# Attention units in another order on all engines, output projection per 8 heads

### Which function is being tuned?

```python
def attn_layer(x, Wqkv, qs, ksc, Wo):          # x: 16 x 128 x 128, 16 heads of 64
    q, k, v = split(x @ Wqkv)
    q = q / max(norm(q), 1e-12) * qs           # the same for k with ksc
    q = q * cos * scale + rotate_half(q) * sin * scale
    k = k * cos / scale + rotate_half(k) * sin / scale
    out = local_attention(q, k, v)             # windows of 32, each sees the one before
    return out @ Wo

for i in range(6):
    x = attn_layer(shift_tokens(x), Wqkv[i], q_scale[i], k_scale[i], Wo[i]) + x
    x = ffn_layer(shift_tokens(x), ...) + x
```

### What does the change do?

In each step TensorE now starts with the output transpose of unit k-3, does both q/k projections of unit k one after the other, writes the masks of unit k-1, and only then transposes. The weighted values of unit k-2 go ahead of the similarities of unit k-1. The output projection runs in every step over the 8 heads of its unit, at the end of the step, and behind the transpose of x in odd steps; VectorE adds a residual in every step. On VectorE the weighting of unit k-2 goes ahead of the row maximum of unit k-1, and the subtraction of the maximum goes last. ScalarE takes the exponentials a step later, takes the transposed x ahead of v, and does the guard: a Relu with bias -1e-24 and a bias in the logarithm in place of the VectorE maximum. GpSimd scales ahead of the low part of x.

```diff
--- before.py
+++ after.py
@@ -160,7 +160,7 @@
         xTl = sb("xTl", [P, 2, P], F32R)
         xTf = sb("xTf", [P, 2, P])
         lnbias = sb("lnbias", [P, 1])
-        tiny = sb("tiny", [P, 2, 2 * HQ])
+        guard = sb("guard", [P, 2])
         mx = sb("mx", [P, 2, HQ])
         pr = sb("pr", [P, 2, HQ, P])
         pT = sb("pT", [P, 2, HQ, P])
@@ -426,7 +426,7 @@
                 return at.vwn * (16 * NVW) + (self.l * (16 * NVW * UNITS // 2) + (1 - back) * 16 * NVW)
 
             def all_y(self):
-                return self.bbase + (B + UCREDIT)
+                return self.base + (UNITS + UCREDIT)
 
 
         @block.sync
@@ -678,10 +678,10 @@
                         at = Unit(i, k)
                         add(at, 0, u_rota, u_sca, u_adda)
                         add(at, 1, u_rotb, u_scb, u_addb)
+                        scale(at, 0, u_adda, u_ta_ps, u_sca)
+                        scale(at, 1, u_addb, u_tb_ps, u_scb)
                         if at.half == 1:
                             xT_low(at.bpair, ly.nx(at, 2))
-                        scale(at, 0, u_adda, u_ta_ps, u_sca)
-                        scale(at, 1, u_addb, u_tb_ps, u_scb)
 
                 sc = qks_all[:, bass.ds(l, 1), :, :].rearrange("p o a d -> p (o a) d")
                 for c in range(2):
@@ -718,12 +718,13 @@
         @block.vector
         def _(dve):
             dve.memset(v1[:, :, D:D + 1], 1.0).then_inc(dve_const, 1)
-            dve.memset(tiny[:], 1e-24).then_inc(dve_const, 1)
+            dve.memset(guard[:, 0:1], -1e-24)
+            dve.memset(guard[:, 1:2], 1e-24 * 2.0 ** 16).then_inc(dve_const, 1)
             dve.memset(kz2[:], 0.0).then_inc(dve_const, 1)
             dve.memset(x[:, B:XN, :], 0.0).then_inc(dve_const, 1)
             dve.memset(lnbias[:], float(np.log(2.0 ** 8))).then_inc(dve_const, 1)
             start_with_credit(dve, ["kz_done", "mx_done", "sub_done", "den_done", "rden_done"],
-                              ["u_rota", "u_rotb", "u_ssq_raw", "u_ssq", "u_mx", "u_sub", "u_rden", "u_o", "u_y"])
+                              ["u_rota", "u_rotb", "u_ssq_raw", "u_mx", "u_sub", "u_rden", "u_o", "u_y"])
             dve.sem_inc(f_z, 1)
             dve.sem_inc(f_x, GROUPS)
             def norm_stats(count, src, eps):
@@ -940,16 +941,14 @@
                     if ab == 1:
                         ins.then_inc(u_ssq_raw, 1)
 
-                def guard(at):
-
-                    dve.wait_ge(u_ssq_raw, ly.n(at))
-                    dve.tensor_tensor(ssq[:, :, :], ssq[:, :, :], tiny[:, :, :], ALU.max).then_inc(u_ssq, 1)
-
-                def softmax_front(at):
+                def row_max3(at):
 
                     dve.wait_ge(u_s_ps, ly.n(at))
                     dve.wait_ge(u_sub, ly.n(at, 1))
                     dve.tensor_reduce(mx[:, :, :], S3, AX.X, ALU.max).then_inc(u_mx, 1)
+
+                def less_max3(at):
+
                     dve.wait_ge(u_mx, ly.n(at))
                     dve.wait_ge(u_pT_ps, ly.n(at, 2))
                     dve.tensor_tensor(pr[:, at.half, :, :].rearrange("p r (e j) -> p e r j", e=2), S3,
@@ -968,25 +967,26 @@
                                       ALU.mult).then_inc(u_o, 1)
 
                 def residual_wo(at):
-                    dve.wait_ge(u_y_ps, ly.nb(at))
+                    dve.wait_ge(u_y_ps, ly.n(at))
                     xb = x[:, bass.ds(at.batch, 1), :].rearrange("p o d -> p (o d)")
                     dve.tensor_tensor(xb, xb, TB_[:, 0:D], ALU.add).then_inc(u_y, 1)
 
                 def body(i, k, live):
                     if live(0):
                         at = Unit(i, k)
-                        dve.wait_ge(u_ln, ly.n(at, 1))
                         rotate(at, 0, QKB[at.half], u_sqa, u_adda, u_rota)
+                        dve.wait_ge(u_ssq, ly.n(at, 1))
                         square_sums(at, 0)
                         rotate(at, 1, QKB[1 - at.half], u_sqb, u_addb, u_rotb)
                         square_sums(at, 1)
-                        guard(at)
-                    if live(3) and Unit(i, k - 3).half == 1:
+                    if live(2):
+                        weigh(Unit(i, k - 2))
+                    if live(1):
+                        row_max3(Unit(i, k - 1))
+                    if live(3):
                         residual_wo(Unit(i, k - 3))
                     if live(1):
-                        softmax_front(Unit(i, k - 1))
-                    if live(2):
-                        weigh(Unit(i, k - 2))
+                        less_max3(Unit(i, k - 1))
 
                 unit_steps(dve, body, 3)
 
@@ -1064,7 +1064,7 @@
         @block.scalar
         def _(act):
             start_with_credit(act, ["y_out", "qT_done", "exp_done", "sum_done", "pT_done", "v_done", "oT_done"],
-                              ["u_sqa", "u_sqb", "u_ln", "u_rn", "u_qkTa", "u_qkTb", "u_exp", "u_pT", "u_v", "u_oT"])
+                              ["u_sqa", "u_sqb", "u_ssq", "u_ln", "u_rn", "u_qkTa", "u_qkTb", "u_exp", "u_pT", "u_v", "u_oT"])
             act.sem_inc(f_xT, 1)
             act.wait_ge(ld_first, 16 * N_LD_FIRST)
             act.wait_ge(dve_const, 5)
@@ -1223,7 +1223,7 @@
 
                 def take_oT(at):
                     act.wait_ge(u_oT_ps, ly.n(at))
-                    act.wait_ge(u_y_ps, ly.nb(at, 1))
+                    act.wait_ge(u_y_ps, ly.n(at, 2))
                     act.activation(oT[:, 0, at.half * PAIRS:(at.half + 1) * PAIRS, :],
                                    PT3.rearrange("p (j t) -> p j t", t=P), ACT.Copy).then_inc(u_oT, 1)
 
@@ -1246,9 +1246,12 @@
 
                 def inverse_norm(at):
 
+                    act.wait_ge(u_ssq_raw, ly.n(at))
+                    act.wait_ge(u_rn, ly.n(at, 1))
+                    act.activation(lnr[:, :, :], ssq[:, :, :], ACT.Relu, bias=guard[:, 0:1]).then_inc(u_ssq, 1)
                     act.wait_ge(u_ssq, ly.n(at))
-                    act.wait_ge(u_rn, ly.n(at, 1))
-                    act.activation(lnr[:, :, :], ssq[:, :, :], ACT.Ln, scale=2.0 ** 16).then_inc(u_ln, 1)
+                    act.activation(lnr[:, :, :], lnr[:, :, :], ACT.Ln, scale=2.0 ** 16, bias=guard[:, 1:2]
+                                   ).then_inc(u_ln, 1)
                     act.wait_ge(u_ln, ly.n(at))
                     act.wait_ge(u_scb, ly.n(at, 1))
                     act.activation(rn[:, :, :], lnr[:, :, :], ACT.Exp, scale=-0.5, bias=lnbias[:, 0:1]
@@ -1260,25 +1263,25 @@
 
                 def body(i, k, live):
                     at = Unit(i, k)
-                    if live(0):
-                        squares(at, 0, QKB[at.half], u_qka_ps, u_sqa)
-                    if live(1):
-                        take_T(Unit(i, k - 1), 0, u_ta_ps, u_qkTa)
                     if live(3):
                         take_oT(Unit(i, k - 3))
                     if live(0):
+                        squares(at, 0, QKB[at.half], u_qka_ps, u_sqa)
+                    if live(2):
+                        exps3(Unit(i, k - 2))
+                    if live(0):
                         squares(at, 1, QKB[1 - at.half], u_qkb_ps, u_sqb)
                     if live(1):
-                        take_T(Unit(i, k - 1), 1, u_tb_ps, u_qkTb)
+                        take_T(Unit(i, k - 1), 0, u_ta_ps, u_qkTa)
                     if live(2):
                         take_pT3(Unit(i, k - 2))
+                    if live(1):
+                        take_T(Unit(i, k - 1), 1, u_tb_ps, u_qkTb)
                     if live(0):
-                        take_v3(at)
                         if at.half == 1:
                             take_xT3(at.bpair, TB_[:, 0:P], ly.nx(at, 2))
+                        take_v3(at)
                         inverse_norm(at)
-                    if live(1):
-                        exps3(Unit(i, k - 1))
 
                 def front(g):
 
@@ -1287,7 +1290,7 @@
 
                 def front_ahead(k):
                     if k == 0:
-                        act.wait_ge(u_y, ly.nb(Unit(0, 2 * G - 1)))
+                        act.wait_ge(u_y, ly.n(Unit(0, HALVES * G - 1)))
                         front(0)
 
 
@@ -1575,12 +1578,15 @@
                 def transpose_x3(slot, ps):
                     pe.transpose(ps, xin3[:, slot, :], ident[:, :]).then_inc(x3_ps, 1)
 
-                def sims3(at):
+                def mask3(at):
 
                     pe.wait_ge(u_sub, ly.n(at, 1))
                     for e in range(2):
                         pe.matmul(bank[3 + e][:, 0:PAIRS * 2 * WINDOW], ident_bf[:, :],
                                   mask_bf[:, :, :].rearrange("p r j -> p (r j)"), start=True, stop=False)
+
+                def sims3(at):
+
                     pe.wait_ge(u_qkTb, ly.n(at))
                     pe.sem_inc(pe_go, 1)
                     for r in range(PAIRS):
@@ -1626,43 +1632,44 @@
 
                 def project_wo(at):
                     pe.wait_ge(u_oT, ly.n(at))
-                    for j in range(INNER // P):
+                    pe.wait_ge(u_y, ly.n(at, 1))
```

(37 more changed lines are left out.)

### What did one profiled run look like?

One profiled execution on the slowest core, in us unless ns is written; L12 is line 12 of the kernel. 1 busy time (PEld: TensorE's weight loads), 2 busy tenths in 40 slices (PEclk: granted clock), 3 DMA queues, 4 the chain that ended last, 5 costly groups with the idle time before them and its releaser, 6 DMA issues.

```text
span 2418.6 us, 90807 instructions
## 1 busy us (share of the span) xinstructions
PE 1994.2 (82%) x35138; PEld 1613.7 (67%) x35138; DVE 1712.5 (71%) x3131; ACT 1280.0 (53%) x2982; POOL 1139.1 (47%) x1094
## 2 busy tenths in 40 slices
PE   5799993699976999868999669997689996799975
PEld 3588882577754777656777557776467775577754
DVE  5444446688855888657888558886588885588866
ACT  1255552566633666536666236664366662466642
POOL 1011113566624666436666246663366662566632
PEclk8799996899988999988999879998899997899987
DMA  4000000222211222203222022222032220222210
GB/s 139 5 5 5 4 4 0 76 68 66 66 35 54 65 66 66 56 13 84 67 66 65 24 59 67 66 66 55 21 80 66 66 65 15 68 66 66 66 47 21
DMA packets 169604, 124.49 MB, mean 51 GB/s; under 512 B 56169, under 2 KB 166182, under 8 KB 169254
## 3 DMA queue, kind: packets, MB, share of 16 engines
q1 hardware_dynamic: 169510, 123.05, 19.6%
HBM read 25.38 MB, written 1.05 MB: 11 GB/s over the span
## 4 chain that ended last, share of the span: by engine, by line
PE 42%; issue 27%; POOL 17%; DVE 5%; ACT 3%; POOLq 1%; DMA 1%; SPq 0%; ACTq 0%; DVEq 0%
POOL ra L657 8%; PE psum L1630 6%; DVE rt L933 4%; PE psum L1572 4%; POOL qks L665 4%; PE psum L1547 4%; PE psum L1615 3%; PE psum L1549 3%; PE psum L1591 3%; PE psum L1548 3%; PE psum L1496 2%; PE psum L1503 2%; ACT sq L1216 2%; PE psum L1623 2%; POOL xTl L673 2%
## 5 line engine op out<-in xcount | busy, mean ns | idle before, releaser
L657 POOL TENSOR_TENSOR ra<-rt 128x512 f32<-128x512 f32 x384 | 493.0, 1284 | 434.0 <-DVE rt L933 434.0
L933 DVE TENSOR_TENSOR rt<-psum,rot_tab 128x1024 f32<-128x1024 f32 x384 | 469.6, 1223 | 155.1 <-ACT sq L1216 155.1
L665 POOL TENSOR_TENSOR qks<-ra,rn 128x512 f32<-128x512 f32 x384 | 393.1, 1045 | 94.3 <-ACT rn L1254 94.2
L1547 PE MATMUL psum<-wh,xTh 128*128 128x512 f32 x576 | 286.5, 497 | 25.0 <-POOL xTl L673 15.8
L1572 PE MATMUL psum<-ident,qks 128*128 128x128 f32 x1536 | 238.8, 279 | 66.5 <-POOL qks L665 63.6
L1572 PEld LDWEIGHTS psum<-ident,qks 128*128 128x128 f32 x1536 | 185.1, 142 | 151.8 <-issue 75.4
L1259 ACT ACTIVATE pr<-pr 128x512 f32<-128x512 f32 x192 | 121.1, 631 | 289.3 <-DVE pr L955 289.3
L938 DVE TENSOR_REDUCE ssq<-sq 128x8 f32<-128x512 f32 x384 | 259.6, 676 | 0.0
L1216 ACT ACTIVATE sq<-psum 128x512 f32<-128x512 f32 x384 | 227.3, 592 | 30.6 <-PE psum L1549 25.8
L1221 ACT ACTIVATE qkT<-psum 128x512 f32<-128x512 f32 x384 | 228.2, 594 | 15.6 <-PE psum L1572 14.6
L1549 PE MATMUL psum<-wh,xTl 128*128 128x512 f32 x576 | 233.8, 406 | 0.0
(11 more groups left out here) (155 smaller groups left out, 3850.9 us busy)
## 6 DMA issues: line engine op xcount, KB each, us to landing
vw<-v SPq DMA_DIRECT2D x1152, 65.0 KB, 2.0
vw<-v SPq DMA_DIRECT2D x384, 32.5 KB, 1.8
wst<-in_L_ffn_Wqkv SPq DMA_DIRECT2D x28, 256.0 KB, 3.6
wst<-in_L_ffn_Wqkv SPq DMA_DIRECT2D x7, 512.0 KB, 5.5
wo<-in_L_ffn_Wo SPq DMA_DIRECT2D x7, 512.0 KB, 4.0
xin<-x SPq DMA_DIRECT2D x108, 32.0 KB
xin<-x SPq DMA_DIRECT2D x108, 31.8 KB
w1st<-in_L_ffn_W SPq DMA_DIRECT2D x7, 341.0 KB, 4.0
```

The source lines that it names most:

```text
L657: pool.tensor_tensor(halves(ra[:, ab, :]), halves(rt[:, ab, 0, :]), halves(rt[:, ab, 1, :])[:, :, ::-1, :], ALU.add).then_inc(add_done, 1)
L665: pool.tensor_tensor(qks[:, ab, :].rearrange("p (g d) -> p g d", d=DH), ra[:, ab, :].rearrange("p (g d) -> p g d", d=DH), rn[:, ab, :].uns ...
L933: dve.tensor_tensor(rt[:, ab, :, :], qk_bank.unsqueeze(1).to_broadcast([P, 2, HW]), rot_tab[:, :, :, :, :].rearrange("p c a h d -> p c (a ...
L1547: pe.matmul(ps, xh, whi, start=True, stop=False)
```

### How fast was the old version?

| | |
|---|---|
| median of 3 runs | 2419.29 us |
| profiled execution, its time / its span | 2421.28 us / 2418.6 us |
| busy, share of the span: TensorE, VectorE, ScalarE, GpSimd | 82%, 71%, 53%, 47% |
| window 1200 to 1260 us (attention): TensorE, VectorE, ScalarE, GpSimd busy | 56.11, 52.27, 39.99, 38.09 us of 60 |
| granted TensorE clock in that window / over the span | 1.00 / 0.921 |
| chain that ended last: TensorE, issue, GpSimd, VectorE, ScalarE | 42%, 27%, 17%, 5%, 3% |

### What was predicted before the run?

TensorE was taken to bound the attention stage; the terms summed to +0.05 us per pair, nearly zero, and six shorter tails gave back about 5 us, so 2414 us was predicted, range 2360 to 2460 us.

### Did it help?

Change in run time: +1.6%.

The changed kernel takes 2458.89 us (median of 4 runs, 2441.53 to 2465.22) against 2419.2 us of the kernel before. The ratio is 1.0157 with a 95% interval of 1.0128 to 1.0186: slower, where about 2414 us had been forecast; the time lies at the upper end of the range of 2360 to 2460 us. The profiled execution took 2465.22 us, with a span of 2463.1 us.

The account below looks back on a forecast made before the run.

Parts of the forecast that it names:

- the waits of before go: Attention stage, TensorE: gaps ending on GpSimd and VectorE, about 0.65 us per pair, and part of the loop-edge wait go; together -1.05.
- the guard, moved to ScalarE, is off the path: Norm: VectorE loses 0.76 us per unit; ScalarE's extra step of about 0.22 us fits in its idle time.
- the second residual is off the path: VectorE gains one residual add of 0.29 us per pair but is no longer close to the bound.
- the output projection waits for the copies of x: Odd units: sharing a bank with the transpose of x, it waits for two ScalarE copies, about 0.7 us.
- v waits for the rotation: Each unit: v projection reuses the first projection's bank, ready about 0.25 us late after square and rotation; 0.5 us per pair.
- The sum: Change per pair of units: -1.05, then +0.5 + 0.2 + 0.7 of new waits and about -0.3, giving +0.05 us.
- TensorE's work is unchanged: Output projection: eight output products per pair as before, now as four and four; no added time.
- about 0.2 us per pair stays as a wait at the edge of the hardware loop: Loop edge: of about 1.25 us waiting per pair before the change, 0.2 us stays.
- the projections that follow each other and the similarity products: TensorE, per pair: about -0.3 us for groups that follow directly; +0.2 us as similarities wait for the second copy.
- The prediction's slower case: Waits for the rotation and x copies each 0.2 us longer: +0.6 us per pair, about 2465 us; slower had chance 0.41.

### Why was the prediction wrong?

The main cause of the loss is two new waits of TensorE for a PSUM bank that another engine still reads. The prediction named both; it failed in the size of one of them and in taking TensorE's own work as unchanged. In odd steps the output projection follows a transpose of x in the same bank, and its first instruction came 0.87 us behind that transpose, waiting for two ScalarE copies. In every step the v projection overwrites the bank of the first q/k projection, which ScalarE must square and VectorE rotate first, and it came 0.83 us behind the transpose ahead of it, where the kernel before needed 0.36 us. In the new order TensorE is ready for v 2.09 us after the last pass of the first projection starts (measured with half of the rotation left out), and that chain takes 2.51 us; in the order before 3.03 us or more passed between the two.

With the transpose of x moved to another bank, and the wait for its copies with it, the kernel took 2394.59 us: the change turns from a ratio of 1.0157 to the time before into 0.9916. With half of each rotation left out and the wait for x kept, it took 2386.07 us (ratio 0.9865). With the transpose of x in another bank and ScalarE taking v ahead of x it took 2374.39 us (ratio 0.9826), although v still came 0.84 us behind. So the order by itself gains; it takes both waits together to lose, and either one taken away brings the kernel below the time before the change. In a loop turn of four units the two waits cost 2 x 0.71 + 4 x 0.42 = 3.10 us; the turn grew by only 0.96 us, because the rest of it became shorter.

Point by point:

- **That the waits of before go was right.** Before the change the q/k transposes waited 3.2 us for GpSimd in a 120 us window and the output transposes 2.0 us for VectorE; after the change both waited 0.0.
- **That the guard, moved to ScalarE, is off the path was right, though its extra step took 0.31 us and not 0.22.** With the guard back on VectorE the kernel took 2451.85 us, a ratio of 1.0155 against 1.0157, and a loop turn of 31.30 us against 31.17. That the second residual is off the path was not tested by itself; it was still there in the runs that beat the kernel before.
- **That the output projection waits for the copies of x, about 0.7 us, was right in size.** Its start stood 0.87 us behind the transpose of x; with the wait away it stood 0.16 us behind, so the wait cost 0.71 us.
- **That v waits for the rotation was right as a mechanism and wrong in size; this is the term that failed most.** The sum had 0.25 us per unit, 0.5 us per pair. Measured by the half rotation it is 0.42 us per unit, 0.84 us per pair. The chain is serial: the last pass of the first projection at 1232.04 us, the square at 1232.55, the rotation at 1233.27, v at 1234.55. How the 0.25 us was worked out is not on record, so it stays open whether the chain was taken too short or TensorE's work ahead of v too long.
- **That TensorE's work is unchanged was right by count and wrong by time.** One output projection of 16 instructions took 1.78 us from start to start; two of 8 took 1.00 and 0.99 us, 0.21 us more per pair, where the sum had nothing. With the transpose of x in another bank a group of 8 right behind that transpose took 0.90 us, so part of this depends on what runs ahead of the group.
- **That about 0.2 us per pair stays as a wait at the edge of the hardware loop was wrong the other way.** Nothing of it is left: the odd steps that end a turn and those that do not took 8.23 and 8.22 us.

The sum was +0.05 us per pair; a pair grew by 0.48 us, half of the 0.96 us of a loop turn. The distances between starts say where the difference lies. From the transposes to v a pair lost 0.91 us, 0.41 more than the 0.5 forecast. From the transpose of x to what follows it lost 0.76 us, 0.06 more than the 0.7 forecast. The output products lost 0.21 us. What is left, the waits that went, the projections that follow each other and the similarity products, gained 1.40 us where the sum had 1.05 + 0.3 - 0.2 = 1.15. Together that is 0.05 + 0.41 + 0.06 + 0.21 - 0.25 = 0.48 us.

The forecast of 2414 us does not follow from that sum. It takes 5 us off the time before and leaves out the +0.05 us, which is another 5 us over 96 pairs, so the sum gives about 2419 us. The prediction's slower case (both waits 0.2 us longer than estimated, +0.6 us per pair, 2465 us) came close to the measured 2458.89 us partly by luck: the wait for the copies was as long as estimated, only the wait for the rotation was longer (0.34 us per pair), and the 0.21 us of the output products, which the case did not have, stood in for most of the rest.

The profile's idle columns hide the size of the wait for the rotation. The wait of v shows as 0.17 us idle, since the transposes ahead of it (start 1233.72) are given an end at 1234.38, but the v projection starts 0.42 us later than with half of the rotation left out. The Trainium skill, Perfetto Trace Analysis, section Identifying the Most-Contended Engine, says that the busy share of matmuls is not a good measure of how close a kernel is to the roofline, because pipelined TensorE instructions look smaller in the trace. This case's trace agrees that the share is a poor measure: it rose from 82% to 83% while the same work took 44.5 us longer. Here, though, the transposes look longer than they are and cover part of a wait; the distances between starts gave the cost.

The waits themselves can't be left out, only moved: in both places TensorE writes over columns of the bank that are still to be read. The Trainium skill, PSUM — Partial Sum Buffer, section PSUM bank collisions raise a hardware error, asks for semaphores by bank (strictly by bank and quadrant) and not by address. No run here lets two engines meet in one bank, so none shows what happens then. The run that moved the transpose of x chose a bank in which nothing happens until the next output transpose, a full output projection later, so that 0.90 us of projection covers the copies.

### What carries over to other kernels?

Ahead of a reorder, list for each shared PSUM bank who writes it next and which serial chain on other engines must end first, and put at least that chain's length of independent TensorE work between the two. Here 2.09 us of work stood against a chain of 2.51 us. One bank chosen otherwise, and ScalarE taking v first again, made a reorder of ratio 1.0157 into one of 0.9826. Measure waits of TensorE as the distance of its starts against a step without the wait, since the idle column showed 0.17 us of 0.42.

### What did the hardware show that was not expected?

TensorE stopped in the middle of a group, though the profile shows no engine that it waited for. In the changed kernel, timeline and stretches of TensorE in the third layer (the stretches: length, busy of TensorE, its weight load, VectorE, ScalarE and GpSimd; then granted clock, DMA share, GB/s):

```profile
1154.40 0.70 PE L1597 MATMUL psum<-qkT 64*32 64x32 f32 x50
1157.05 0.34 PE L1597 MATMUL psum<-qkT 64*32 64x32 f32 x14 [1.94 <-issue]
...
1162.33 0.63 PE L1550 MATMUL psum<-wh,xTh 128*128 128x512 f32 x1
1162.76 0.63 PE L1551 MATMUL psum<-wl,xTh 128*128 128x512 f32 x1
```

```profile
1154.00:1156.00 2.00, 1.11 (x84) 0.84 (x79) 1.35 (x3) 0.26 (x1) 1.25 (x1) 1.00 0.21 41
1156.00:1158.00 2.00, 0.75 (x15) 0.36 (x15) 0.53 (x1) 0.17 (x1) 0.00 (x0) 0.82 0.00 1
1158.00:1160.00 2.00, 1.67 (x8) 1.68 (x9) 0.16 (x1) 1.57 (x6) 0.28 (x1) 0.50 0.03 8
...
1162.00:1164.00 2.00, 2.00 (x7) 1.22 (x6) 0.63 (x1) 1.31 (x4) 0.18 (x1) 0.50 0.35 83
```

The similarity products stop for 1.94 us between the 50th and the 51st of their 64 instructions, with "issue" as the releaser. In the 2 us in which most of the stop lies the granted clock was 0.82 on average, after 1.00, and behind it 0.50, that is 1.2 in place of 2.4 GHz. The passes of a projection then start 0.43 us apart (1162.33 and 1162.76 us) where the same two in an undisturbed step start 0.23 us apart (1232.27 and 1232.50 us). Such stops came in both kernels, around the entry and the exit of the hardware loop, by the list of waits of each, before and after:

```profile
PE psum L1615 <- issue: 15.1, 12, 2.0
```

```profile
PE psum L1597 <- issue: 32.3, 17, 2.6
```

The columns are the total in us, the times and the longest. The stops grew by 17 us, nearly all of it behind the loop; one stop in each first turn of a layer came in both kernels, 10.4 us in six before and 10.6 us in six after. They are no rival for the main cause, since the 36 steady turns have no stop of over 0.3 us, and the fastest experiment, with x in another bank and v first, has 32.9 us of stops as well. The clock behind them differed, though: in two of the six first turns it was below 1.00 before the change (0.95), in five after it (0.90 to 0.95). A first turn of the changed kernel took 33.06 us at 1.00, 34.07 to 34.50 at 0.95 and 35.50 to 35.59 at 0.90. An estimate from these lengths is that the lower clock costs 8.5 us in the changed kernel and 4 us in the one before, so some 4.5 us of the loss. What sets the stops was not tried. The trace has one hint: in the 2 us before each of the stops of more than 1 us (8 before the change, 16 after), or during it, a packet moved in the DMA queue that the profile calls "instruction", which moved 82 to 84 packets in the whole execution. In stretches of the same length 8 us later it did so for 2 of the 8 and 8 of the 16. The four runs of the changed kernel spread over 24 us, with a mean granted clock of 0.934 in the fastest and 0.923 in the slowest.
